# Reordering the first x loads and re-spacing the later layer norms in a gated-attention and ternary-FFN kernel on eight cores

## What was changed

Three places. The fourth to the tenth x tile are asked for once the third of the four pieces of the value weights has landed (before: the second). The norms of later groups' tiles come at every ninth step (before: every eighth), in group 0 from step 14 on (before: 12). Their x is asked for six ticks ahead of the statistics (before: five), and `x1b` is made two ticks behind them (before: three) and stored four ticks behind them (before: five).

```diff
-        LN_AT[USTART[10 * (_g - 1)] + (12 if _g == 1 else 6) + 8 * _i] = _k
+        LN_AT[USTART[10 * (_g - 1)] + (14 if _g == 1 else 6) + 9 * _i] = _k
 ...
                 if k == 3:
-                    E.wait_ge(s_val[1], 16)
+                    E.wait_ge(s_val[2], 16)
 ...
-                k = LN_AT.get(tick + 5)          # SyncE: load xv
+                k = LN_AT.get(tick + 6)
 ...
-                k = LN_AT.get(tick - 3)          # VectorE: make_x1b
+                k = LN_AT.get(tick - 2)
 ...
-                k = LN_AT.get(tick - 5)          # ScalarE: store x1b
+                k = LN_AT.get(tick - 4)
```

## The computation

```python
def attn(x):                                   # x = _layernorm(input)
    v = x @ value_W.T
    stacked = stack([v] + [roll(v, -s, axis=1) for s in (-32,-16,-4,-1,1,4,16,32)])
    gates = sigmoid(x @ gate_W.T)              # 9 gate matrices of D x D
    out = sum(stacked * gates)
    return layernorm(out) * gamma + beta
def ffn(x):                                    # ternary weights, 8-bit activations
    h = silu(depthwise_conv3(bit_linear(x, w1)))
    return bit_linear(h, w2)
x = x + _layernorm(attn(_layernorm(x)))
x = x + _layernorm(ffn(_layernorm(x)))
```

## Where the time went without the edit

| | before |
|---|---|
| time, median of three (range) | 2190.77 us (2186.06 to 2195.72) |
| profiled execution: time, span of the slowest core | 2187.14 us, 2185.6 us (core 6) |
| spans of the eight cores | 2165.5 to 2185.6 us |
| mean granted TensorE clock of the cores | 0.986 to 0.994 |
| busy on the slowest core: TensorE, VectorE, ScalarE, GpSimd | 94%, 69%, 53%, 24% |
| DMA, whole span | 382.53 MB, mean 175 GB/s |

### Its profile

How to read it: one execution, slowest core, us unless ns; L and a number is a source line. 1 busy time by engine, 2 the same in 40 slices (tenths; PEclk the granted TensorE clock), 3 DMA queues, 4 the chain that set the end, 5 groups by cost and what they waited for, 6 DMA issues and landing times.

```text
span 2185.6 us, 34652 instructions; the slowest of 8 cores (2165.5 to 2185.6 us)
## 1 busy us (share of the span) xinstructions
PE 2046.0 (94%) x10358; PEld 996.0 (46%) x10466; DVE 1515.7 (69%) x2199; ACT 1152.4 (53%) x1599; POOL 515.1 (24%) x856
## 2 busy tenths in 40 slices
PE   5998998999999999999998556999999999999998
PEld 2443443444444444444444223555555555555653
DVE  3246553677745777457766889879879789788782
ACT  2222323777655788789954765444444444444420
POOL 2000000556514552035420442010010101101111
PEclk9999999999999999999999999999999999999999
DMA  9798999999998899999976222022110120111122
GB/s 208 191 226 212 244 235 269 330 325 326 333 281 280 284 313 322 293 329 307 322 237 207 75 73 69 20 54 53 41 55 22 53 57 37 54 50 39 40 64 72
DMA packets 169106, 382.53 MB, mean 175 GB/s; under 512 B 71542, under 2 KB 80070, under 8 KB 162264
## 3 DMA queue, kind: packets, MB, share of 16 engines
q1 hardware_dynamic: 134456, 273.31, 41.6%
q10 hardware_dynamic: 32592, 86.03, 10.5%
q0 software_dynamic: 1872, 20.97, 6.1%
HBM read 300.43 MB, written 86.02 MB: 177 GB/s over the span
## 4 chain that ended last, share of the span: by engine, by line
PE 76%; DMA 9%; DVE 6%; issue 5%; ACT 2%; SPq 2%; POOL 1%; DVEq 0%; ACTq 0%; POOLq 0%
PE ps L1077 36%; PE ps L1130 18%; PE ps L1092 16%; DMA vr<-v_dram 6%; PE ps L1063 4%; DVE cv L695 2%; SPq L395 1%; DMA gate_t<-gate_prep 1%; DVE hs L823 1%; DVE cv L674 1%; DMA v_dram<-gr 1%; DMA gate_t<-gw_dram 1%; ACT cv L919 1%; DMA gate_t<-value_prep 1%; DVE mt L785 0%
## 5 line engine op out<-in xcount | busy, mean ns | idle before, releaser
L1077 PE MATMUL ps<-gate_t,x1T 128*128 128x512 bf16 x4512 | 996.0, 380 | 19.3 <-DMA gate_t<-gate_prep 7.0
L1077 PEld LDWEIGHTS ps<-gate_t,x1T 128*128 128x128 bf16 x4608 | 451.6, 98 | 561.6 <-issue 23.9
L1092 PE MATMUL ps<-k3w,m_t 128*128 128x386 bf16 (+1 forms) x2816 | 509.9, 325 | 69.8 <-DVE cv L695 69.2
L1130 PE MATMUL ps<-m_t,hs 128*128 128x512 fp8e4 x2048 | 489.3, 379 | 0.0
L892 ACT ACTIVATE gr<-ps 128x1024 bf16<-128x1024 f32 x288 | 291.1, 1016 | 343.8 <-PE ps L1077 266.0
L919 ACT ACTIVATE cv<-ps,cw_s 128x384 f32<-128x384 f32 (+1 forms) x352 | 200.4, 569 | 432.9 <-PE ps L1092 432.9
L1092 PEld LDWEIGHTS ps<-k3w,m_t 128*128 128x128 fp8e4 x2816 | 271.9, 98 | 296.8 <-issue 108.4
L669 DVE TENSOR_TENSOR pr<-gr,vr 128x1024 bf16<-128x1024 bf16 x256 | 176.4, 689 | 262.3 <-ACT gr L892 217.5
L674 DVE SCALAR_TENSOR_TENSOR cv<-ps,cw_s,cv 128x384 f32<-128x384 f32 (+1 forms) x352 | 210.8, 599 | 147.7 <-ACT cv L919 146.4
L1130 PEld LDWEIGHTS ps<-m_t,hs 128*128 128x128 bf16 x2048 | 200.0, 98 | 205.5
L689 DVE TENSOR_TENSOR acc<-acc,pr 128x1024 f32<-128x1024 f32 x224 | 272.7, 1217 | 0.0
(11 more groups left out here) (107 smaller groups left out, 1437.6 us busy)
## 6 DMA issues: line engine op xcount, KB each, us to landing
vr<-v_dram SPq DMA_DIRECT2D x259, 256.0 KB, 9.5
wf<-w_prep SPq DMA_DIRECT2D x128, 512.0 KB, 11.0
gate_t<-gw_dram SPq DMA_DIRECT2D x27, 2048.0 KB, 12.9
gate_t<-gate_prep POOLq DMA_DIRECT2D x9, 2048.0 KB, 19.3
gw_dram<-gate_t ACTq DMA_DIRECT2D x9, 2048.0 KB, 16.3
xt<-x_tm SPq DMA_DIRECT2D x32, 512.0 KB, 6.9
x_dram<-acc ACTq DMA_DIRECT2D x32, 512.0 KB, 8.0
xt<-x_dram SPq DMA_DIRECT2D x32, 512.0 KB, 3.7
```

What stands on the lines that cost most here:

```text
L1077: mm = E.matmul(ps[:, u + h, :], x1T[:, t % 9, kc, :], gate_t[:, unit % 2, kc, 512 * h:512 * h + 512], start=(kc == 0), stop=(kc == DC - 1))
L1092: mm = E.matmul(ps[:, 4 + f % 3, 0:w], m1_t[:, hc, 128 * kc:128 * kc + 128], k3w[p % 2][:, kc, 0:w], start=(kc == 0), stop=(kc == DC - 1))
L1130: mm = E.matmul(ps[:, u + h, :], hs[p % 3][:, kc, 128 * tt:128 * tt + 128], m2_t[:, kc, 512 * h:512 * h + 512], start=(kc == 0), stop=(kc ...
```

## Timing with the edit

The edit hardly moved the run time (+0.37%).

The change made the kernel slower: 2203.57 us (median of 18 runs, 2194.83 upwards) against 2197.52 us (18 runs, 2186.06 upwards) before. The ratio is 1.0037, with a 95% interval of 1.0022 to 1.0051. Some of the runs were disturbed; the ratio leaves these out, the two medians do not.

The account below looks back on a forecast made before the run. TensorE, 94% busy, was taken as the bound, so only its waits count. Up to 7 us for the gate load plus 2 us for rows of v, less an us or two, gave 2182 us, range 2169 to 2194.

Parts of the forecast that it names:

- The step that failed: Wait of 4.62 us at 159.71: x asked and xv freed one tick earlier, rows of v sooner; say 2 us.
- The term that was right: TensorE's 6.97 us wait at 199 us for a gate matrix: load freed from the deviation, up to 7 us gained.
- The start: Fourth x tile behind one more piece of the value weights: sent some 3 us later, less beside it; counted as nothing.
- The way to the slow side that was named: Fourth x tile near 20 us still takes 9.31, TensorE starts 4 us later, gate loads slow rows: 2196 us; slower 0.09.
- The likeliest outcome of the forecast: Whole kernel's time within 0.5% of before, chance 0.51; faster by over 0.5% had 0.40, slower 0.09.

## Looking back

### Why the forecast was wrong

The forecast was 2182 us, faster by some 9 us; the kernel became slower by 0.37%. **The main cause is one digit: x for the norms asked six ticks ahead in place of five.** With that digit alone put back the kernel ran at 0.9966 of the time before (interval 0.9941 to 0.9991) in place of 1.0037 (1.0022 to 1.0051); with `x1b` three ticks behind instead, the same digit is worth 1.0011 against 0.9945. Both pairs have intervals that do not meet, and say the same: the sixth tick costs 0.7%, about 15 us, of which 9.7 to 9.8 us lie in the mean core's first group of gate units (277.0 us with it and 267.2 without, 275.1 and 265.4 in the second pair). It costs that where the gate load goes out with the x tile and the rows; with the norms shifted so that the gate load no longer waits for the deviation of its own unit, the whole change with the sixth tick ran at 0.9970.

*The step that failed.* The forecast said that asking for x one tick earlier, and freeing its buffer one tick earlier, lets SyncE issue the rows of v (what VectorE multiplies with the gates) sooner, worth some 2 us. Instead it cost about 15. The forecast looked at when a load is asked for and not at what stands behind it. In SyncE's order five ticks ahead means: first the row of v of the norm's own step, then the x tile. Six ticks ahead puts the x tile (512 KB) in front of that row (256 KB). VectorE needs the row first: it must do the step's product before it comes to the statistics of that x. On the slowest core after the change the row was asked for at 199.50 us, 0.60 us behind the x tile, and used at 224.72, after 25.2 us; with the digit put back it was asked for ahead of the x tile and used after 18.6 us. The row was not asked for sooner or later: in the six norms of every core between 110 and 330 us SyncE issued it 0.07 us after the product that frees its buffer, with either digit, and in the median it landed 23.9 us after that product when it stood behind the x tile and 17.8 us when it stood ahead. So what changed is the time of the transfer, and the rows had nothing to gain from a freer SyncE. (With `x1b` three ticks behind, the sixth tick holds the row's issue back as well, by 2.36 us in the median, because SyncE first waits for `x1b`.) The x tile gained nothing either: VectorE used it 27.6 us after its issue (198.90 to 226.47) with the sixth tick and 25.0 with the digit put back.

*How one late row costs 15 us.* The delay feeds itself. One reciprocal deviation on GpSimd stands in front of the next gate load, and through `x1b` it frees the x buffer, so gate load, x load and the next rows go out within 2 us (197.88 to 199.50 on the slowest core after the change), and the late row lands some 25 us later. Only then come product, statistics and deviation, some 8 to 9 us, and the next burst: one turn was 33.8 us (x loads at 198.9 and 232.7) on the slowest core after the change, 32.2 with the digit put back, 31.2 with the spacing alone, where a unit of TensorE takes 28.7. Whenever the turn is longer than the unit VectorE falls back, until TensorE has no free PSUM buffer and the gate load, which waits for the deviation, comes late too; that step is read from the waits and not tested by itself. The waits on TensorE that this left per core, in the mean, were 6.5 us for gate matrices and 4.8 us for ScalarE between 68 and 345 us, against 3.1 and 0.3 with the sixth tick and the two-tick `x1b` both put back.

*The order within a queue.* The Trainium skill says on the page "DMA: Bandwidth & Descriptors", section "Queues, rings and completion order", that a DMA engine takes up the descriptors of a ring in order and takes turns between the queues' rings packet by packet. The traces agree as far as they go: the row issued 0.60 us behind the x tile was used 25.2 us after its issue, and one issued ahead of it after 18.6 us; the taking of turns itself no run here shows.

*The term that was right.* The forecast read the largest wait as a gate load stuck behind a deviation, and counted on nine steps between norms to free it: about 9 us in all. With the spacing alone the kernel ran at 0.9953 (0.9931 to 0.9974), some 10 us less, and the mean wait for gate matrices fell from 5.9 to 3.8 us per core. The mechanism was only half right: the forecast assumed that VectorE follows TensorE closely, so that a deviation five ticks ahead of a gate load has long been done. It lags by up to about seven steps (the program gives it three result buffers and TensorE four PSUM buffers, and TensorE waited for a free one, as at 192.87 us on the slowest core after the change), and there each gate load from 130 us on still went out 2 us after a deviation had begun (195.96, then 197.88). With the norms shifted to start at step 19, which puts the deviation behind the gate load of the same tick in GpSimd's program, those waits were zero on all eight cores, and the whole change with that shift ran at 0.9970.

*The rest.* The start was forecast to cost nothing, and it cost nothing: first value product at 28.2 us, first gate product at 67.6, in the mean, before and after; adding the third piece to the spacing gave 0.9945. Asking for the x behind the third piece only traded a later start of the load for a shorter one (5.69 us in place of 9.31). Whether `x1b` two ticks behind has a cost of its own is open: 0.9966 against 0.9945 and 1.0037 against 1.0011 both lean that way, and so do the stages, by 1.8 and 1.9 us, but the intervals overlap. The way to the slow side that was named, a late start together with gate loads that slow the rows, had the rows right and the cause wrong: 2196 us was given for it. The likeliest outcome of the forecast, a time within 0.5% of before, took place, but on the slow side and as the balance of a gain and an unforeseen loss; that is luck and no support for its sum. Two slips in the working change nothing: 9 us less an us or two gives 2183 to 2184 us and not 2182, and the DMA engines, read as 90% and more busy in the first group, stand at 7 to 9 tenths in the slices there.

### What to carry to other kernels

On an engine that issues DMAs in program order, "ask one step earlier" also means "ahead of what stood in front": before moving a load, list which loads it overtakes, and which of them the consumer needs first. Where one small result releases several large loads at once, measure the turn (release, slowest load, compute, next release) against the work period; a turn that is a few per cent longer costs in every period, and it shows as many stalls of one to three microseconds rather than as one that catches the eye. And a change of several parts needs runs that undo one part each: here one part gained 0.5%, another lost 0.7%, and the time of the whole alone would have condemned both.

### What the hardware showed that was not expected

In the profiled execution of every kernel here the cores end in a pattern by twos: of cores 0 and 1, 2 and 3, 4 and 5, 6 and 7 one ends later than the other, mostly by 8 to 30 us and not always the same one (before: 2185.2 and 2175.5, 2165.5 and 2182.5; after: 2170.2 and 2199.9, 2201.5 and 2172.6). After the change, from the second unit of the group on, the gaps in TensorE's units begin at 192.87 us on core 2 and only at 270.09 us on its neighbour, core 3. The Trainium skill's page "HBM Reference", section "Specifications (TRN2)", says that the two cores of a pair share the bandwidth of one memory domain; that would fit, but no run here had one core of a pair idle, so it is not shown.

A wait on TensorE can also cost after it ends. On core 2 after the change the granted clock was 0.76 in the 7 us around the wait of 3.64 us for a gate matrix, a mean of the two levels 2.4 and 1.2 GHz, and 1.00 in the stretches beside it; the block of 128 products that followed took 29.47 us, where the same block behind a gapless unit takes 27.80. These rows are the windows of that core (us of the stretch; busy us and count of TensorE, its weight loads, VectorE, ScalarE and GpSimd; clock, DMA share, GB/s):

```profile
210.00:217.00 7.00, 5.55 (x54) 2.53 (x51) 0.00 (x0) 1.02 (x1) 0.00 (x0) 1.00 0.81 164
217.00:224.00 7.00, 4.82 (x15) 1.93 (x16) 0.00 (x0) 0.00 (x0) 0.00 (x0) 0.76 0.99 398
224.00:231.00 7.00, 7.00 (x34) 3.14 (x32) 6.28 (x9) 1.41 (x2) 1.08 (x2) 1.00 0.59 147
```
